# A decoder layer on eight cores: another order for the last stage, its own room for each tile's probabilities, and two more products on Pool

## The chip, the cores and the metric

The kernel runs on the eight cores of one Trainium2 chip. Each core takes 16 of the 128 sequences and computes the whole layer for them; the cores share nothing but copies of the mask and the weights. The metric is device time in microseconds of the slowest core, lower is better. Each core has TensorE (PE in the profile; its weight loads are PEld), VectorE (DVE), ScalarE (ACT), GpSimd (POOL, called Pool here) and SyncE (SP), which here only issues DMAs. TensorE writes into eight PSUM banks, which VectorE and ScalarE read and Pool cannot.

## What is computed

```python
# x: (128, 64, 128), ctx: (128, 64, 128)
x = layernorm(x + mamba(x))
x = layernorm(x + cross_attention(x, ctx, ctx, mask))     # 16 heads of 8
x = layernorm(x + tanh(((x @ W1) @ W2) @ W3 + bias))

def mamba(x):
    raw, gate = split(x @ W_in)                           # 256 channels each
    h = silu(causal_conv(raw, 4 taps) + conv_b)
    ts, B, C = split(h @ W_x)                             # 64, 16 and 16 columns
    dt = softplus(ts @ W_dt + b_dt)
    state = exp(dt * A) * state + dt * B * h              # along the sequence, 16 states a channel
    y = sum over states of state * C  +  h * D
    return (y * silu(gate)) @ W_out
```

## The kernel before

**Groups and tiles.** A core's 16 sequences form two groups (g = 0, 1) of eight, 512 rows each. Row-wise work (normalisations, attention) cuts a group into four tiles of 128 rows (two sequences). Part "a" of a group is its first two tiles, part "b" the other two.

**The scan.** The recurrence of one group takes 16 steps, 32 in all. A step s covers 32 channels times 4 states twice (128 partitions, two halves of 512 columns). For a step, ScalarE makes exp(dt A) into PSUM (L711), Pool makes dbu = (dt h) times B (L1238, 128x1024), VectorE runs two scans (L989), and then the states are multiplied by C: on VectorE (L997, with C in PSUM) or, for the steps that the table POOL_C lists, on Pool (L1246, with C in SBUF). TensorE adds the products up over the states into y (L661). dbu has three buffers and the states six. Pool's program runs dbu of step s+1 and then, if step s-1 is in POOL_C, its product. What a step needs on all partitions (dt, u = dt h, B, C) is spread by DMAs on SP's queue, in a fixed order: `spread_dt`, `spread_u`, `spread_b`, `spread_c`.

**Before the first step** VectorE computes the first two dbu without a DMA: h spread by TensorE times B (`early_inputs`, L965), then times dt (`early_dbu`). `step_sizes(0, 0)` (L956) finishes dt of the first 128 channels, from which SP spreads dt and u.

**Fitting the rest in.** The work of TensorE besides the scan stands in a table, WORK: for each step a list of (name, group, bank). Entry 33 is everything that is left after the scan, the last stage. Names: `y1` is the second half of y; `outp` its output projection plus x; `x1tr` the transposes of the normalised rows; `qT` the queries; `sc0` to `sc3` the scores of a tile (two banks); `pt0` to `pt7` transposes of the probabilities, two to a tile; `pv0` to `pv3` probabilities times values; `atr` and `wo` the attention output; `x2tr` and `ffn` the feed-forward. A suffix a or b names the part. A bank is written only when its previous content has been read. KEEP_WARM puts idle matmuls on a zero tile (`warm`, L469) ahead of a named piece, BEGUN starts later sums early. ScalarE's, VectorE's and Pool's orders are written out by hand.

**The last stage** finishes group 0 (attention output of its last tile, second and third normalisation, feed-forward) and does all of group 1 after y. On VectorE `less_maxima` (L1046 and L1051) subtracts each row's maximum from the scores into `pr`, which has two buffers; ScalarE takes exponentials in place (L769) and copies the transposes to `prT` (L699), which has three; `divide` (L1059, L1060) divides by the sum; `add_residual` (L1029), `statistics` (L1008 to L1014) and `normalise` (L1021) follow. Pool takes the power -0.5 of the variances (`deviation`, L1279), normalises rows of group 0 (L1271) and adds group 0's feed-forward to x2 (L1258). The output of group 0 and of parts a and b of group 1 is stored in this order.

## Time and profile before

| | us |
|---|---|
| median of three runs | 197.94 (197.78 to 198.91) |
| the profiled execution: its own time | 198.1 |
| its span, core 4, the slowest (the others 191.5 to 196.5) | 196.6 |
| busy of the span: PE / DVE / ACT / POOL | 154.1 / 159.8 / 103.9 / 133.7 |
| mean granted TensorE clock of core 4 (of the others 0.758 to 0.912) | 0.759 |
| from gating the second half of y (148.66) to the end of the span | 47.9 |

The span runs from the first instruction of the core to its last; about 1.5 us of the execution's time lie around it. A row of a timeline is: start in us, duration in us, engine, source line, operation, what it writes and reads with shapes, a count when alike instructions are merged, and in brackets how long the engine stood idle before and what it waited for. A row of a windows view gives busy time of each engine in a stretch with the number of instructions, then the mean granted TensorE clock as a share of 2.4 GHz, the share of the DMA engines, and GB/s.

### The profile page before, as it was taken

What the parts mean: (1) busy time and instruction counts of PE and PEld (TensorE: products, weight loads), DVE (VectorE), ACT (ScalarE), POOL (GpSimd) and SP (SyncE); (2) the same over time, 40 slices, a digit from 0 to 9 for tenths busy, and PEclk for the clock granted to TensorE, in tenths of its full rate; (3) what the DMA queues carried; (4) which work ended last, traced back from release to release, by engine and by line L of the source; (5) the groups of instructions that cost most, each with busy time, mean ns of one, the idle gap of its engine ahead of it and who ended that gap; (6) DMA issues with size and microseconds to landing.
All of it is one profiled execution on the core that took longest, in us unless ns stands there. A gap on an engine that the chain in (4) does not pass through costs nothing.

```text
span 196.6 us, 3294 instructions; the slowest of 8 cores (191.5 to 196.6 us)
## 1 busy us (share of the span) xinstructions
PE 154.1 (78%) x838; PEld 69.4 (35%) x843; DVE 159.8 (81%) x253; ACT 103.9 (53%) x165; POOL 133.7 (68%) x83
## 2 busy tenths in 40 slices
PE   6999999996397596769459997978777889986650
...
GB/s 91 237 11 13 128 182 213 205 226 212 158 152 0 32 229 234 170 23 83 271 212 92 2 0 0 3 7 23 27 2 0 2 0 3 0 3 0 19 61 30
DMA packets 15872, 16.49 MB, mean 84 GB/s; under 512 B 4839, under 2 KB 9646, under 8 KB 15854
## 3 DMA queue, kind: packets, MB, share of 16 engines
...
q14 instruction: 11, 0.09, 0.2%
...
## 4 chain that ended last, share of the span: by engine, by line
PE 34%; DVE 25%; issue 13%; SPq 9%; POOL 6%; DMA 5%; ACT 5%; DVEq 1%; POOLq 0%; ACTq 0%
DVE st L989 10%; SPq L305 8%; PE ps L661 5%; DVE st L997 4%; PE ps L457 3%; DMA u_rep<-u 3%; DMA b_rep<-bc_rows 3%; PE ps L606 3%; PE ps L429 3%; PE ps L599 3%; POOL dbu L1238 2%; PE ps L451 2%; PE ps L617 2%; DVE prT L941 2%; PE ps L535 2%
## 5 line engine op out<-in xcount | busy, mean ns | idle before, releaser
L989 DVE TENSOR_TENSOR_SCAN st<-ps,dbu 128x512 f32<-128x512 f32 x64 | 74.7, 1207 | 2.6 <-ACT ps L711 1.7
L1238 POOL TENSOR_TENSOR dbu<-u_rep,b_rep 128x1024 f32<-128x1024 f32 x30 | 70.2, 2362 | 5.7 <-DMA u_rep<-u 5.7
L711 ACT ACTIVATE ps<-dt_rep,a_rep 128x504 f32<-128x504 f32 x60 | 40.6, 683 | 23.0 <-DVE st L989 22.3
L661 PE MATMUL ps<-st,ysel 128*32 128x512 f32 x128 | 30.6, 782 | 6.0 <-POOL st L1246 3.3
L1246 POOL TENSOR_TENSOR st<-st,c_rep 128x1024 f32<-128x1024 f32 x12 | 28.3, 2358 | 6.2 <-DVE st L989 6.2
L997 DVE TENSOR_TENSOR st<-st,ps 128x1024 f32<-128x1024 f32 x19 | 22.7, 1194 | 0.0
L1279 POOL TENSOR_TENSOR rstd<-var_eps,minus_half 128x2 f32<-128x2 f32 (+1 forms) x9 | 7.3, 811 | 21.9 <-DVE var_eps L1014 21.9
L699 ACT ACTIVATE prT<-ps 128x512 f32<-128x512 f32 x16 | 9.1, 596 | 11.5 <-PE ps L606 11.4
L606 PE MATMUL ps<-ident,pr 128*128 128x128 f32 x64 | 10.5, 307 | 3.8 <-DVE att L1060 3.8
L661 PEld LDWEIGHTS ps<-st,ysel 128*32 128x32 f32 x128 | 4.1, 119 | 24.5 <-issue 24.3
L617 PE MATMUL ps<-v_bd,prT 128*64 128x18 f32 x256 | 9.8, 220 | 2.3 <-ACT prT L699 1.9
L1046 DVE TENSOR_REDUCE nmax<-ps 128x16 f32<-128x1024 f32 x8 | 9.7, 1216 | 2.2 <-PE ps L599 2.2
L769 ACT ACTIVATE pr<-pr 128x1024 f32<-128x1024 f32 x8 | 8.4, 1054 | 5.7 <-DVE pr L1051 5.7
L617 PEld LDWEIGHTS ps<-v_bd,prT 128*64 128x64 f32 x256 | 9.1, 151 | 6.0 <-issue 5.9
L606 PEld LDWEIGHTS ps<-ident,pr 128*128 128x128 f32 x64 | 7.8, 152 | 8.6 <-issue 8.5
L599 PE MATMUL ps<-k_bd,qT 64*64 64x512 f32 x64 | 10.3, 720 | 0.3 <-ACT qT L791 0.3
L531 PE MATMUL ps<-h,w_x 128*96 128x512 f32 x8 | 5.9, 831 | 5.9 <-DVE h L950 5.2
L1051 DVE TENSOR_TENSOR pr<-ps,nmax 128x1024 f32<-128x1024 f32 x8 | 9.8, 1224 | 0.8
L720 ACT ACTIVATE ps<-c_rep 128x512 f32<-128x512 f32 x15 | 8.9, 591 | 2.1 <-DVE st L997 2.1
L1258 POOL TENSOR_TENSOR f<-x,f 128x512 f32<-128x512 f32 x1 | 1.3, 1267 | 12.5 <-ACT f L784 12.5
L514 PE MATMUL ps<-xTp,w_conv 128*128 128x512 f32 x16 | 9.0, 714 | 0.0
L1285 POOL TENSOR_TENSOR dbu<-dbu,b_rep 128x512 f32<-128x512 f32 x2 | 2.5, 1268 | 9.4 <-ACT dbu L699 9.4
...
## 6 DMA issues: line engine op xcount, KB each, us to landing
...
```

Of the source, the lines that this page charges most:

```text
L305: sp.dma_start(dst[:, half * NG // 2 + j, :], src[j * C32:(j + 1) * C32, half, :].unsqueeze(1).to_broadcast([C32, N4, R])).then_inc(loaded ...
L599: last = mm(banks[half][b * S:(b + 1) * S, :], qT[heads, (2 * c + b) * S:(2 * c + b + 1) * S], k_bd[heads, 2 * c + b, :, :], start=False, ...
L606: last = nc.tensor.transpose(bank[:, i * P:(i + 1) * P], pr[:, c // 2 % 2, c % 2, i * P:(i + 1) * P], ident[:, :])
L617: last = mm(bank[b * S:(b + 1) * S, pair * 2 * VW:(pair + 1) * 2 * VW], src[:, (pair % 4) * P + b * S:(pair % 4) * P + (b + 1) * S], v_bd[ ...
L661: last = mm(ps[j * C32:(j + 1) * C32, Y_BANK, :], ysel[:, :], st[:, states(s), c * R:(c + 1) * R], start=False, stop=q == NQ - 1, skip_gro ...
L711: A(da[:, c, :].rearrange("p (b s) -> p b s", b=NB)[:, :, 1:], src.rearrange("p (b s) -> p b s", b=NB)[:, :, 1:], ACT.Exp, scale=a_rep[:, ...
L989: V.tensor_tensor_scan(st[:, states(s), c * R:(c + 1) * R], da[:, c, :], dbu[:, s % NDB, c * R:(c + 1) * R], 0.0, ALU.mult, ALU.add).then_ ...
L997: V.tensor_tensor(both, both, ps[:, C_BANK, :].unsqueeze(1).to_broadcast([P, 2, R]), ALU.mult).then_inc(cs_ready, 1)
L1046: V.tensor_reduce(nmax[:, i % 2, :], src, AX.X, ALU.max, negate=True).then_inc(max_ready, 1)
L1051: read_out(V.tensor_tensor(pr[:, i % 2, :, :].rearrange("p c (h s) -> p (c h) s", s=S), src, nmax[:, i % 2, :].unsqueeze(2).to_broadcast([ ...
L1238: Q.tensor_tensor(dbu[:, s % NDB, :].rearrange("p (c r) -> p c r", c=2), u_rep[:, first:first + 2, :], b_rep[:, q, :].unsqueeze(1).to_broa ...
L1246: Q.tensor_tensor(both, both, c_rep[:, q, :].unsqueeze(1).to_broadcast([P, 2, R]), ALU.mult).then_inc(cs_pool, 1)
```

## The change

- POOL_C gets steps 3 and 23: 14 of 32 C products on Pool. The very last product (second half of step 31, on VectorE) is done in two halves of its rows, TensorE adds each, and the gating of the second half of y is done in parts a and b, with `outp` a waiting for a's gating only.
- `step_sizes(0, 0)` stands ahead of `early_inputs(0)`.
- The probabilities of group 1 get room of their own for every tile, in `u_rep` and, transposed, in `dt_rep`, which the scan has finished with; x2 of group 1 goes to `b_rep`. The waits for free buffers fall away for group 1.
- Entry 33 of WORK has another order and other banks. ScalarE and VectorE follow: all four tiles' maxima first, the last tile's in two halves, then four divisions.
- `pv` waits for each of its two transposes separately.
- f + x2 of group 0 moves from Pool to VectorE, the third normalisation of group 0 from Pool to ScalarE (`normalise`, as scale and shift, with a small `shift` made on VectorE). Normalisations of part a stand between the two steps of the statistics of part b.
- The zero tile is 128 columns wide, read four times over; KEEP_WARM has 12 idle matmuls instead of 21.

```diff
-    POOL_C = (6, 9, 12, 15, 17, 19, 21, 22, 25, 27, 29, 30)
+    POOL_C = (3, 6, 9, 12, 15, 17, 19, 21, 22, 23, 25, 27, 29, 30)
...
-             ("qTa", 1, 3), ("sc0", 1, 4), ("qTb", 1, 6), ("sc1", 1, 0), ("x2tr", 0, 7), ("sc2", 1, 4), ("pt0", 1, 2), ("pt1", 1, 3),
+             ("sc0", 1, 4), ("qTb", 1, 6), ("sc1", 1, 0), ("sc2", 1, 2), ("pt0", 1, 6), ("pt1", 1, 7), ("sc3", 1, 4),
...
-    KEEP_WARM = {("raw0", 0): ("raw0", 0, 1), ("sc1", 0): ("pt0", 0, 3), ("pv0", 0): ("pv0", 0, 3), ("pv1", 0): ("pv1", 0, 3), ("pv2", 0): ("pv2", 0, 3),
-                 ("pv3", 0): ("pv3", 0, 4), ("atrb", 1): ("atrb", 1, 2), ("x2trb", 1): ("x2trb", 1, 2)}
-
-    BEGUN = {("pt6", 0): ((1, "outpa"), (1, "outpb")), ("atrb", 1): ((1, "ffna"),), ("x2trb", 1): ((1, "ffnb"),)}
+    KEEP_WARM = {("raw0", 0): ("raw0", 0, 2), ("pv1", 0): ("pv1", 0, 2), ("pv2", 0): ("pv2", 0, 2), ("pv3", 0): ("pv3", 0, 4),
+                 ("x2tra", 1): ("x2tra", 1, 2)}
+
+    BEGUN = {("pt6", 0): ((1, "outpa"), (1, "outpb")), ("x2tra", 1): ((1, "ffna"), (1, "ffnb"))}
...
-        warm = sb("warm", [P, R], BF16)
+        warm = sb("warm", [P, P], BF16)
...
+        def probs(g, i):
+            return pr[:, i % 2, :, :] if g < G - 1 else u_rep[:, 2 * i:2 * i + 2, :]
+        def probs_t(g, j):
+            return prT[:, j % 3, :] if g < G - 1 else dt_rep[:, j, :]
...
-                    released(pe, "y1", g)
+                    if part == "a":
+                        pe.wait_ge(y_gated, 1)
+                    else:
+                        released(pe, "y1", g)
...
             exp_probs(1, 0)
-            copy("x2tr", 0, x2T[:, :])
+            exp_probs(1, 1)
             copy_probs(1, 0)
-            exp_probs(1, 1)
+            exp_probs(1, 2)
             copy_probs(1, 1)
-            exp_probs(1, 2)
+            exp_probs(1, 3)
             copy_probs(1, 2)
-            exp_probs(1, 3)
-            tanh_ffn(0)
             copy_probs(1, 3)
             copy_rows("atr", 1, "a", attT)
+            copy("x2tr", 0, x2T[:, :])
             copy_rows("atr", 1, "b", attT)
+            tanh_ffn(0)
...
+            act.wait_ge(shift_ready, 1)
+            for part in "ab":
+                last = normalise(part)
+            last.then_inc(o_ready[""], 1)
...
+            step_sizes(0, 0)
             early_inputs(0)
-            step_sizes(0, 0)
             step_inputs(0, 0)
...
-            divide(1, 0)
-            less_maxima(1, 3)
-            add_ffn_bias()
-            divide(1, 1)
-            divide(1, 2)
-            dve.wait_ge(r3_ready, 1)
-            statistics(2, f)
-            divide(1, 3)
+            less_maxima(1, 3, (slice(0, 1), slice(1, 2)))
+            for i in range(NP):
+                divide(1, i)
             add_residual(1, "a")
             statistics(1, x1[:, 1, :, :], "a")
-            normalise(1, x1[:, 1, :, :], x2, x2_ready, "a")
+            add_ffn_bias()
             add_residual(1, "b")
-            statistics(1, x1[:, 1, :, :], "b")
-            normalise(1, x1[:, 1, :, :], x2, x2_ready, "b")
+            statistics(1, x1[:, 1, :, :], "b", lambda: normalise(1, x1[:, 1, :, :], x2_last, x2_ready, "a"))
+            dve.wait_ge(f_ready, 1)
+            V.tensor_tensor(f[:, :, :], x2[:, :, :], f[:, :, :], ALU.add).then_inc(f_summed, 1)
+            normalise(1, x1[:, 1, :, :], x2_last, x2_ready, "b")
+            dve.wait_ge(f_summed, 1)
+            statistics(2, f)
             add_ffn("a")
-            statistics(3, f1, "a")
-            normalise(3, f1, o[:, 1, :, :], o_ready["a"], "a")
+            statistics(3, f1, "a", output_shift)
             add_ffn("b")
-            statistics(3, f1, "b")
+            statistics(3, f1, "b", lambda: normalise(3, f1, o[:, 1, :, :], o_ready["a"], "a"))
...
-            add_ffn(0)
+            deviation(1, "a")
+            deviation(1, "b")
             deviation(2)
-            deviation(1, "a")
-            normalise(2, f, o[:, 0, :, :], o_ready[""])
-            deviation(1, "b")
```

How the change moves instructions, at three places. VectorE before, in the last stage, from the maxima of group 1's tiles (nmax, then pr) over the divisions (rden, att) to the statistics of f:

```order
L1046 TENSOR_REDUCE nmax<-ps 128x16
L1051 TENSOR_TENSOR pr<-ps,nmax 128x1024
...
L1059 RECIPROCAL rden<-ps 128x16
L1060 TENSOR_TENSOR att<-ps,rden 128x128
L1046 TENSOR_REDUCE nmax<-ps 128x16
L1051 TENSOR_TENSOR pr<-ps,nmax 128x1024
L1034 TENSOR_TENSOR f<-ps,ffn_rep 128x512
```

The same place of VectorE now, from the third tile's maxima to the residual of part a (L1079):

```order
L1101 TENSOR_REDUCE nmax<-ps 128x16
L1103 TENSOR_TENSOR u_rep<-ps,nmax 128x1024
L1101 TENSOR_REDUCE nmax<-ps 128x8
L1103 TENSOR_TENSOR u_rep<-ps,nmax 128x512
...
L1113 RECIPROCAL rden<-ps 128x16
L1114 TENSOR_TENSOR att<-ps,rden 128x128
...
L1079 TENSOR_TENSOR x<-ps,x 128x256
```

Three tiles' maxima and one division stood ahead of the fourth tile; now the fourth follows at once, in halves, and the four divisions come behind it.

TensorE before, in the last stage, from the scores of tile 1 (L590, L599) over x2tr of group 0 (L429) to pv of tile 0 (L617) and ffn of group 0 (L457):

```order
L590 MATMUL ps<-maskneg,identb 128x512 x2
L599 MATMUL ps<-k_bd,qT 64x512 x4
L429 MATMUL ps<-ident,x 128x128 x4
L590 MATMUL ps<-maskneg,identb 128x512 x2
L599 MATMUL ps<-k_bd,qT 64x512 x4
L606 MATMUL ps<-ident,pr 128x128 x8
L590 MATMUL ps<-maskneg,identb 128x512 x2
L599 MATMUL ps<-k_bd,qT 64x512 x4
L617 MATMUL ps<-v_bd,prT 64x18 x16
L606 MATMUL ps<-ident,pr 128x128 x8
L457 MATMUL ps<-w_ffn,x2T 128x128 x4
```

TensorE now, from the last pt pair (L628) to wob and the beginnings of the last ffn (L461); L448 are transposes, L476 products with weights:

```order
L628 MATMUL ps<-ident,u_rep 128x128 x8
L639 MATMUL ps<-v_bd,dt_rep 64x18 x16
L448 MATMUL ps<-ident,att 128x128 x2
L639 MATMUL ps<-v_bd,dt_rep 64x18 x16
L476 MATMUL ps<-wT,attT 128x128 x2
L448 MATMUL ps<-ident,x 128x128 x4
L448 MATMUL ps<-ident,att 128x128 x2
L476 MATMUL ps<-w_ffn,x2T 128x128 x4
L476 MATMUL ps<-wT,attT 128x128 x2
L435 MATMUL ps<-warm 128x512 x2
L461 MATMUL ps<-ffn_rep,ones 128x256 x2
```

The transposes x2tr and the product ffn of group 0 left their places among the scores and pv and now stand behind woa, the latter ahead of wob.

Pool in the first group's scan before, from dbu of steps 2 and 3 over u of the second half (L1254) to dbu of steps 9 to 11 behind the product of step 6 (L1246):

```order
L1238 TENSOR_TENSOR dbu<-u_rep,b_rep 128x1024 x2
L1254 TENSOR_TENSOR u<-dt,h 128x512
L1238 TENSOR_TENSOR dbu<-u_rep,b_rep 128x1024 x5
L1246 TENSOR_TENSOR st<-st,c_rep 128x1024
L1238 TENSOR_TENSOR dbu<-u_rep,b_rep 128x1024 x3
```

and now:

```order
L1297 TENSOR_TENSOR dbu<-u_rep,b_rep 128x1024 x2
L1313 TENSOR_TENSOR u<-dt,h 128x512
L1297 TENSOR_TENSOR dbu<-u_rep,b_rep 128x1024 x2
L1305 TENSOR_TENSOR st<-st,c_rep 128x1024
L1297 TENSOR_TENSOR dbu<-u_rep,b_rep 128x1024 x3
L1305 TENSOR_TENSOR st<-st,c_rep 128x1024
```

The product of step 3 stands ahead of dbu of steps 6 to 8.

## Rows read from the trace of the kernel before

**Rows 1.** Page, part 5: a C product on VectorE, busy us, mean ns, idle.
```profile
L997 DVE TENSOR_TENSOR st<-st,ps 128x1024 f32<-128x1024 f32 x19 | 22.7, 1194 | 0.0
```

**Rows 2.** Windows, core 4: first group's scan, last stage; PE, PEld, DVE, ACT, POOL busy.
```profile
39.90:85.63 45.73, 32.40 (x152) 9.91 (x150) 45.38 (x43) 33.02 (x55) 44.35 (x22) 0.71 0.62 149
157.00:178.00 21.00, 18.21 (x190) 11.14 (x189) 13.13 (x25) 10.69 (x17) 6.66 (x7) 0.84 0.01 2
```

**Rows 3.** Timeline, head: start, us, engine, line: the zero tile, an idle matmul.
```profile
1.24 0.48 DVE L1110 MEMSET warm<- 128x512 bf16 x1 [1.24 <-PEq L1330]
...
6.52 0.39 PE L469 MATMUL ps<-warm 128*128 128x512 bf16 x1
```

**Rows 4.** Timeline, before the first step: h times B; Abs of the second dt.
```profile
21.14 0.69 DVE L965 TENSOR_TENSOR dbu<-ps,b_rep 128x512 f32<-128x512 f32 x1 [0.76 <-PE ps L499]
...
30.28 0.60 ACT L747 ACTIVATE dt<-ps 128x512 f32<-128x512 f32 x1 [0.61 <-PE ps L535]
```

**Rows 5.** Timeline, first group: Pool's u and product 15, VectorE's statistics.
```profile
38.68 1.27 POOL L1254 TENSOR_TENSOR u<-dt,h 128x512 f32<-128x512 f32 x1
...
83.27 2.36 POOL L1246 TENSOR_TENSOR st<-st,c_rep 128x1024 f32<-128x1024 f32 x1
...
93.03 0.89 DVE L1008 BATCH_NORM_STATS2 stats<-ps 128x6 f32<-128x128 f32 x4 [1.86 <-PE ps L451]
```

**Rows 6.** Timeline, second group: Pool's dbu 25 to 27, VectorE's scan 26.
```profile
114.38 7.04 POOL L1238 TENSOR_TENSOR dbu<-u_rep,b_rep 128x1024 f32<-128x1024 f32 x3
...
122.99 2.33 DVE L989 TENSOR_TENSOR_SCAN st<-ps,dbu 128x512 f32<-128x512 f32 x2
```

**Rows 7.** Windows, core 0, four us of the second group's scan.
```profile
126.00:130.00 4.00, 4.00 (x12) 0.51 (x11) 3.90 (x5) 2.26 (x4) 1.92 (x2) 0.50 0.00 0
```

**Rows 8.** Timeline of VectorE, last stage.
```profile
148.66 0.69 DVE L1004 TENSOR_TENSOR yg<-ps,sg 128x512 f32<-128x512 f32 x1 [0.91 <-PE ps L661]
...
159.36 1.23 DVE L1046 TENSOR_REDUCE nmax<-ps 128x16 f32<-128x1024 f32 x1 [1.70 <-PE ps L599]
...
164.88 1.23 DVE L1046 TENSOR_REDUCE nmax<-ps 128x16 f32<-128x1024 f32 x1 [0.47 <-PE ps L599]
...
172.09 0.68 DVE L1034 TENSOR_TENSOR f<-ps,ffn_rep 128x512 f32<-128x512 f32 x1
...
177.22 0.87 DVE L1008 BATCH_NORM_STATS2 stats<-f 128x6 f32<-128x128 f32 x4 [0.75 <-POOL f L1258]
...
179.74 0.42 DVE L1029 TENSOR_TENSOR x<-ps,x 128x256 f32<-128x256 f32 x1
...
182.36 0.77 DVE L1021 TENSOR_SCALAR x<-x,mv,rstd 128x128 f32<-128x128 f32 x2 [0.95 <-POOL rstd L1279]
...
186.18 0.60 DVE L1021 TENSOR_SCALAR x<-x,mv,rstd 128x128 f32<-128x128 f32 x2 [1.55 <-POOL rstd L1279]
...
193.77 0.60 DVE L1021 TENSOR_SCALAR ctx_in<-x,mv,rstd 128x128 f32<-128x128 f32 x2 [1.24 <-POOL rstd L1279]
```

**Rows 9.** Timeline of TensorE, last stage: x2tr, pt pair, pv, ffn of group 0.
```profile
162.28 0.72 PE L429 MATMUL ps<-ident,x 128*128 128x128 f32 x4 [0.56 <-POOL x L1271]
...
164.68 1.27 PE L606 MATMUL ps<-ident,pr 128*128 128x128 f32 x8
...
167.63 1.26 PE L617 MATMUL ps<-v_bd,prT 128*64 128x18 f32 x32
...
169.92 1.24 PE L457 MATMUL ps<-w_ffn,x2T 128*128 128x128 f32 x8
```

**Rows 10.** Timeline of ScalarE, last stage: exponentials of a tile, two copies.
```profile
162.01 1.06 ACT L769 ACTIVATE pr<-pr 128x1024 f32<-128x1024 f32 x1 [1.46 <-DVE pr L1051]
...
165.53 1.12 ACT L699 ACTIVATE prT<-ps 128x512 f32<-128x512 f32 x2 [1.83 <-PE ps L606]
```

**Rows 11.** Timeline of Pool, last stage: deviation of f, normalisation of group 0.
```profile
179.02 1.03 POOL L1279 TENSOR_TENSOR rstd<-var_eps,minus_half 128x4 f32<-128x4 f32 x1 [1.91 <-DVE var_eps L1014]
...
182.25 3.14 POOL L1271 TENSOR_SCALAR ctx_in<-f,mv,rstd 128x128 f32<-128x128 f32 x4
```

More of the change, by code:

```diff
@@ L416, in _, with warm_up @@
             mm = nc.tensor.matmul
+            def warm_up(bank):
+                mm(bank, warm[:, :], warm[:, :].unsqueeze(1).to_broadcast([P, NP, P]), start=True, stop=True)
             def claim(name, g):
@@ L791, in copy_rows, with normalise @@
                 read_out(A(dst[:, rows_in(part)], src[:, rows_in(part)], func, **kw), name + part, g)
+            def normalise(part):
+                for i in PARTS[part]:
+                    last = A(o[:, 0, i, :], f[:, i, :], ACT.Identity, bias=shift[:, i:i + 1], scale=rstd[:, 2, i:i + 1])
+                return last
             def query(g, part=""):
@@ L998, in times_c, with gate_y @@
                                 ALU.mult).then_inc(cs_ready, 1)
-            def gate_y(g, half):
+            def gate_y(g, half, part=""):
                 released(dve, f"gate{half}", g)
```

115 lines of the change are left out of this document (74 added, 41 removed), and 6 rows, old and new, of the table WORK.

## The prediction

> **What bounds the kernel now.** I read the profile in three passes: the page for the two prices of a C product, then busy time by stretches, then each engine's timeline around the places that the diff touches. All times are core 4's, the slowest, whose span of 196.6 us belongs to an execution of 198.1 us.
>
> In the first group's scan, VectorE is busy 45.38 of 45.73 us and Pool 44.35 [rows 2]. Both are full, and Pool has 1.38 us of idle time there. A product of a step's states with C costs VectorE 1.19 us [rows 1] and Pool 2.36 [rows 5]. At the end of that group VectorE waits 1.86 us for TensorE's output projection, at 93.03 [rows 5]. In the second group Pool runs ahead: its dbu products of steps 25 to 27 are done by 121.42, and VectorE starts the scan of step 26 at 122.99 [rows 6].
>
> The last stage runs from the gating of the second half of y at 148.66 to the last normalisation, 193.77 plus 0.60 [rows 8]. No engine is full over it. From 157 to 178 TensorE is busiest, 18.21 of 21 us, VectorE 13.13 [rows 2]. What sets the end is who stands ahead of whom: TensorE waits 0.56 us for Pool's normalised x2 of group 0 with the scores of tile 2 behind it [rows 9], VectorE therefore 0.47 us at 164.88, and VectorE waits 1.55 us for Pool's deviation at 186.18 [rows 8], because Pool is in a normalisation of 3.14 us for group 0 [rows 11].
>
> **The change, part by part.** (Times of the last stage are first given as if the scan ended when it does now.)
>
> *Head.* The memset of the warm tile shrinks to a quarter of its columns, from 0.48 us [rows 3], and TensorE's first matmul waits for it: at best 0.36 us earlier, at worst nothing (if x then lands last). One idle matmul of 0.39 us [rows 3] is added ahead of raw0, where a wait takes most of it; at worst all of it counts. I take -0.2, bounds -0.36 and +0.39.
>
> *dt ahead of h times B.* Now dt stands behind a product of 0.69 us that itself waits 0.76 us for TensorE [rows 4]; dt, its two spreads and the transfers of u behind them on SP's queue move up by 0.7 to 1.0 us. But scan step 2 needs ScalarE's exponentials, which stand behind the Abs at 30.28 that waits for TensorE's dt1 [rows 4], and Pool's u of the second half, with every later dbu behind it, waits for VectorE until 38.68 [rows 5]. Neither hangs on the first transfers. I take 0; with that cover gone the gain would be 1.0, so the bounds are -1.0 and 0. h times B comes 0.7 later and is wanted only after TensorE's dtrep.
>
> *Step 3's C product goes to Pool.* Pool gets 2.36 us more in a stretch with 1.38 us idle, so its product of step 15, now at 83.27 [rows 5], ends about 0.95 later. Behind it are y of the second half, the gating, the projection, and then VectorE's statistics at 93.03. VectorE's own 1.19 us are no gain, since it waits there anyway. I take +0.9; the bounds are -1.19 (Pool's lateness never reaches the path) and +2.36 (its idle gaps stay).
>
> *Step 23's C product goes to Pool.* VectorE loses 1.11 us (1.19 less the overlap of neighbours). Pool's dbu 26 ends at 114.38 plus two thirds of 7.04 plus 2.36, which is 121.4; scan 26 would start at 122.99 - 1.1 = 121.9 [rows 6]. That just fits. On TensorE y of step 23 waits for Pool until 119.1 with the scores of tile 2 behind it, about 1.2 us later than now; VectorE wants them after scan 26, later than 124. I take -1.1, bounds -1.19 and 0.
>
> *Fewer idle matmuls* (21 before, 12 after, not counting the first eight). Cost 0. The cover is VectorE's scan: on core 0 TensorE ran at a granted 0.50 (the 1.2 GHz level) from 126 to 130, busy all 4.00 us, and VectorE was still busy 3.90 [rows 7]. Without cover see the last rival.
>
> *Last stage, entry.* The last C product and the gating in halves let TensorE start on one half while VectorE does the other. A gating of 0.69 becomes 0.42 before TensorE may start (0.42 is the addition of two tiles at 179.74 [rows 8]), the halves of y save about 0.3, VectorE's serial statistics keep the 0.6, and the new order of x1tr and qT gives 0.1 back. First maxima at 158.9 instead of 159.36 [rows 8]: -0.5, bounds 0 and -0.7.
>
> *Four tiles of softmax on VectorE.* x2tr of group 0 leaves its place (0.56 wait and 0.72 work [rows 9]), and the division of tile 0, with the wait for its pv, goes behind the fourth tile. Each tile costs maxima of 1.23 and a subtraction as long, about 2.5 with issue; four make 10.0, and the halves of the last add 0.35 by my estimate. So the last subtraction ends at 169.2, where the operation behind it now starts at 172.09 [rows 8].
>
> *TensorE and ScalarE.* With own room nothing waits for a pv to free a buffer. The second maxima start now at 164.88 - 0.47 - 2.5 = 161.9 [rows 8], so sc1 ends 0.15 ahead of that and, 0.5 earlier, at 161.3. From there TensorE has: sc2 and sc3 at 1.8 each (163.0 to 164.75 now, between its row at 162.28 and VectorE's at 164.88), four pairs of pt at 1.2 (rows of 1.27 that overlap by 0.1), four pv at 1.2, atra 0.4, woa 0.7 [rows 9]. That is 14.3, to 175.6. ScalarE needs 1.06 + 1.12 = 2.2 per tile [rows 10], less than TensorE's 2.4, so it feeds in time. Residual a starts at 175.7, now 179.74 [rows 8]: -4.0.
>
> *To x2.* x2tr of group 0 (0.7), its copy (0.6), ffn of group 0 (1.2) and wob (0.7), with two hand-overs of 0.15, now stand between woa and residual b: 179.2. From a residual to its normalisation takes 182.36 - 179.74 = 2.62 [rows 8]. Here the normalisation of a (0.6) and f + x2 (0.68, formerly on Pool) lie in it, partly in the wait for Pool, so x2 b starts at 182.2; now 186.18: -4.0.
>
> *The end.* x2 b to 182.8. Statistics of f take 1.80 to Pool's start (177.22 to 179.02) and Pool 1.03 [rows 8, 11]: 185.6. VectorE meanwhile adds ffn a and takes its first statistics, then makes the shift (0.2), ends a's statistics (0.55), adds b (0.42), takes statistics (0.5), normalises a (0.6), ends b's (0.55): 188.5. Pool's deviation and hand-overs (0.95) make the last normalisation start at 189.45, now 193.77 [rows 8]: -4.3. The four normalising activations on ScalarE lie beside this; each is shorter than half its 1.12 for two copies [rows 10].
>
> A port that both engines use can lengthen this. VectorE's normalisation of two tiles took 0.77 at 182.36, while Pool was in its 3.14, and 0.60 at 193.77 with Pool idle [rows 8, 11]: 0.17. f + x2 would meet Pool's deviation for b; by the row that is at most 0.2. The Trainium skill (SBUF — State Buffer, section Who interferes with whom) says that a VectorE instruction with two SBUF inputs and a Pool instruction that reads SBUF lock each other out for a whole instruction. By that rule Pool's deviation starts when f + x2 ends, 0.5 later, and the sum would be 193.7.
>
> **Sum.** -0.2 + 0 + 0.9 - 1.1 - 4.3 = -4.7 against the profiled 198.1, so 193.4. The median of the runs shown, 197.94, lies 0.16 lower: 193.2.
>
> **Rivals.**
> *Both products pay.* Pool's lateness in the first group is absorbed and VectorE gains 1.1 there too: 193.2 - 2.0 = 191.2. For it: VectorE is full in rows 2. Against: so is Pool. 0.12.
> *Pool is dearer.* Its 1.38 us of gaps are waits for scans and stay, +1.4, and the margin of 0.5 at scan 26 is missed, +1.1: 195.7. For it: the margin is thin. 0.13.
> *Lock-out.* Pool's deviation for b, wanted from 181.35 on, starts only when f + x2 ends (0.68 from 181.15), 0.5 later: 193.7. For it: the 0.17 above. Against: that is no whole instruction. 0.10.
> *The stage is reordered, not shortened.* The work put behind woa returns on the path to residual b, ffn of group 0 runs at the 1.2 GHz level, and x2 b gains 2 instead of 4: 195.3. For it: all three stand ahead of wob in TensorE's order. Against: the waits named above are gone. 0.10.
> *Half clock (slower than before).* With idle matmuls gone TensorE's list of 14.3 us runs at a granted 0.50 instead of 0.84 [rows 2]: 14.3 x 0.68 = 9.7, so 202.9; it decides from 6.9 us of that list on. For it: core 0's stretch at 0.50 [rows 7]. Against: 18.21 busy of 21 [rows 2], and the new list has fewer gaps. The Trainium skill (TensorE: Matmul & The Clock Gate, section What's actually happening) says that the throttled state is the default and activity releases it, which speaks against removing idle matmuls. 0.05.
>
> **Chances.** The forecast, 192 to 194.8, 0.47; the rivals as given; 0.03 for other delays. The range 191.2 to 195.8 leaves out the half clock, the others' tails, under 2 in 10. A measurement here tells about 1% (2 us) from no change. Faster by over 1% (below 196.0): the forecast, both products, the lock-out and most of the two cases near 195.5, 0.85; within 1% 0.09; slower 0.06.
>
> **What would show it.** Statistics of outp of group 0 about 0.7 later than 93.03; first to last scan no more than 0.5 shorter; first maxima to residual a about 16.8 us instead of 20.4; the last subtraction followed by divisions without a score in between; residual a to the last normalisation 13.8 instead of 14.0. It is wrong if Pool has new idle time before step 15, if VectorE waits for dbu at scan 26, or if the granted clock between maxima and residual is near 0.5.

## The result, and the profile after

| | before, us | changed, us |
|---|---|---|
| median (6 executions each) | 197.86 (195.46 to 200.98) | 191.10 (187.54 to 193.0) |
| profiled execution, its slowest core's span | 198.1, 196.6 | 191.29, 189.8 |

The medians are 6.8 us apart, where 4.7 were forecast; 191.1 lies 0.1 below the range. The ratio is 0.9535, with a 95% interval of 0.9398 to 0.9672: faster. Ratios and their intervals, here and below, compare the fast executions alone, those within 1.5% of the kernel's fastest and without a die that is over 1% longer at a lower clock, while the times given for a kernel are medians of all its executions.

The page of the changed kernel, slowest core (core 2); the last numbers of a group are busy us, mean ns of one, and the idle time ahead of it with what ended it:

```profile
span 189.8 us, 3278 instructions; the slowest of 8 cores (183.2 to 189.8 us)
...
PE 148.4 (78%) x836; PEld 66.1 (35%) x836; DVE 158.1 (83%) x257; ACT 104.6 (55%) x169; POOL 134.2 (71%) x80
...
L1028 DVE TENSOR_TENSOR_SCAN st<-ps,dbu 128x512 f32<-128x512 f32 x64 | 74.8, 1209 | 4.4 <-POOL dbu L1297 2.7
...
L1305 POOL TENSOR_TENSOR st<-st,c_rep 128x1024 f32<-128x1024 f32 x14 | 33.0, 2358 | 1.7 <-DVE st L1028 1.6
...
L1036 DVE TENSOR_TENSOR st<-st,ps 128x1024 f32<-128x1024 f32 x17 | 20.3, 1195 | 0.0
```

Pool has taken two products more, 14 at 2358 ns, with 1.7 us of idle time ahead of them, and VectorE has 17 whole ones left; their prices are those of [rows 1, 5]. VectorE is busy 1.7 us less than before, in a span 6.8 us shorter: it is mostly waiting that has gone. Span and mean granted TensorE clock of some cores of the same execution:

```profile
core 2: 189.8 us, clock 0.780
core 3: 188.1 us, clock 0.791
...
core 6: 183.2 us, clock 0.904
```

Cores 2 and 3 are at a granted 0.81 (between the two levels of 0.50, 1.2 GHz, and 1.00, 2.4 GHz) from about 43 us on, and take 5.5 and 3.8 us longer than the median of the other six, 184.3. The durations of the forecast came from core 4 of the kernel before, which went to 0.81 at about 12 us. So both have to be read. The table below takes core 2 of the kernel before, since core 4 was at 0.50 for part of its last stage (shown further down). VectorE of core 2, from the first two maxima of group 0 to the last normalisation (start, duration, engine, line, operation, what it writes and reads, and the idle time before):

```profile
106.27 1.20 DVE L1101 TENSOR_REDUCE nmax<-ps 128x16 f32<-128x1024 f32 x1
...
113.19 1.20 DVE L1101 TENSOR_REDUCE nmax<-ps 128x16 f32<-128x1024 f32 x1
...
145.70 0.76 DVE L1044 TENSOR_TENSOR yg<-ps,sg 128x256 f32<-128x256 f32 x2 [0.57 <-PE ps L686]
...
155.55 1.22 DVE L1101 TENSOR_REDUCE nmax<-ps 128x16 f32<-128x1024 f32 x1 [1.74 <-PE ps L621]
...
172.52 0.42 DVE L1079 TENSOR_TENSOR x<-ps,x 128x256 f32<-128x256 f32 x1 [0.21 <-PE ps L476]
...
175.94 0.69 DVE L1084 TENSOR_TENSOR f<-ps,ffn_rep 128x512 f32<-128x512 f32 x1 [1.75 <-PE ps L476]
176.55 0.41 DVE L1079 TENSOR_TENSOR x<-ps,x 128x256 f32<-128x256 f32 x1
...
186.96 0.60 DVE L1071 TENSOR_SCALAR ctx_in<-x,mv,rstd 128x128 f32<-128x128 f32 x2 [0.95 <-POOL rstd L1334]
```

And core 6, at full clock, over the last stage:

```profile
143.56 0.76 DVE L1044 TENSOR_TENSOR yg<-ps,sg 128x256 f32<-128x256 f32 x2 [0.38 <-PE ps L686]
...
151.80 1.23 DVE L1101 TENSOR_REDUCE nmax<-ps 128x16 f32<-128x1024 f32 x1 [0.23 <-PE ps L621]
...
161.36 0.69 DVE L1103 TENSOR_TENSOR u_rep<-ps,nmax 128x512 f32<-128x512 f32 x1
...
162.99 0.26 DVE L1113 RECIPROCAL rden<-ps 128x16 f32<-128x16 f32 x1 [0.38 <-PE ps L639]
...
165.06 0.26 DVE L1113 RECIPROCAL rden<-ps 128x16 f32<-128x16 f32 x1 [1.41 <-PE ps L639]
...
166.47 0.26 DVE L1113 RECIPROCAL rden<-ps 128x16 f32<-128x16 f32 x1 [0.76 <-PE ps L639]
...
167.04 0.42 DVE L1079 TENSOR_TENSOR x<-ps,x 128x256 f32<-128x256 f32 x1
...
171.93 0.69 DVE L1251 TENSOR_TENSOR f<-x,f 128x512 f32<-128x512 f32 x1
...
180.46 0.60 DVE L1071 TENSOR_SCALAR ctx_in<-x,mv,rstd 128x128 f32<-128x128 f32 x2 [0.94 <-POOL rstd L1334]
```

The same marks on core 6 of the kernel before (its core 2 needed 9.06, 21.25 and 13.48 us between them):

```profile
146.70 0.69 DVE L1004 TENSOR_TENSOR yg<-ps,sg 128x512 f32<-128x512 f32 x1 [0.71 <-PE ps L661]
...
155.38 1.23 DVE L1046 TENSOR_REDUCE nmax<-ps 128x16 f32<-128x1024 f32 x1 [0.76 <-PE ps L599]
...
175.28 0.42 DVE L1029 TENSOR_TENSOR x<-ps,x 128x256 f32<-128x256 f32 x1
...
189.52 0.60 DVE L1021 TENSOR_SCALAR ctx_in<-x,mv,rstd 128x128 f32<-128x128 f32 x2 [1.24 <-POOL rstd L1279]
```

| VectorE, us between starts | forecast | 0.81: core 2 before, after | full clock: core 6 before, after |
|---|---|---|---|
| gating to first maxima | 0.5 less | 9.06, 9.85 | 8.68, 8.24 |
| first maxima to residual a | 20.4 to 16.8 | 21.25, 16.97 | 19.90, 15.24 |
| residual a to the last normalisation | 14.0 to 13.8 | 13.48, 14.44 | 14.24, 13.42 |
| sum | 45.1 to 40.8 | 43.79, 41.26 | 42.82, 36.90 |

The four divisions now stand behind the last subtraction (161.36), and the last three wait for TensorE's pv (0.38, 1.41, 0.76 us). On core 2 TensorE was at 0.50 from 151 to 155, which puts 1.2 us into its gating to first maxima: core 3, at 0.81 throughout that stretch, took 8.70.

TensorE: second scores, woa, ffn of group 0 and wob on core 2, and the first two of these on core 6:

```profile
156.60 1.29 PE L621 MATMUL ps<-k_bd,qT 64*64 64x512 f32 x8
...
171.39 1.02 PE L476 MATMUL ps<-wT,attT 128*128 128x128 f32 x4
...
174.11 1.73 PE L476 MATMUL ps<-w_ffn,x2T 128*128 128x128 f32 x8 [0.41 <-ACT x2T L725]
175.66 0.71 PE L476 MATMUL ps<-wT,attT 128*128 128x128 f32 x4
```

```profile
152.66 1.09 PE L621 MATMUL ps<-k_bd,qT 64*64 64x512 f32 x8
...
166.22 0.71 PE L476 MATMUL ps<-wT,attT 128*128 128x128 f32 x4
```

From the start of the second scores to that of woa is 14.8 us on core 2 and 13.6 on core 6. On core 2 TensorE has no gap there; it is the bound. wob (175.66) stands behind ffn of group 0 (174.11, 1.73 us), and VectorE waits 1.75 us for that ffn ahead of the bias at 175.94, with residual b behind it.

### The profile page after: what moved, and what is told of

Read it like the earlier page. It is cut to its first block, busy times and chain, and to the rows that moved or that the text cites. A ratio compares the mean times of both kernels' runs of the same rounds, so it can differ in the third digit from the quotient of the medians.

```text
span 189.8 us, 3278 instructions; the slowest of 8 cores (183.2 to 189.8 us)
## 1 busy us (share of the span) xinstructions
PE 148.4 (78%) x836; PEld 66.1 (35%) x836; DVE 158.1 (83%) x257; ACT 104.6 (55%) x169; POOL 134.2 (71%) x80
## 4 chain that ended last, share of the span: by engine, by line
PE 33%; issue 15%; POOL 15%; DVE 13%; DMA 9%; SPq 8%; ACT 5%; DVEq 1%; POOLq 0%; ACTq 0%
POOL dbu L1297 9%; DMA u_rep<-u 9%; SPq L321 7%; PE ps L621 4%; PE ps L686 4%; POOL st L1305 4%; PE ps L628 3%; DVE st L1028 3%; PE ps L639 3%; PE ps L435 2%; PE ps L476 2%; PE ps L612 2%; PE ps L470 2%; PE ps L554 2%; PE ps L448 2%
## 5 line engine op out<-in xcount | busy, mean ns | idle before, releaser
L686 PE MATMUL ps<-st,ysel 128*32 128x512 f32 (+1 forms) x130 | 33.3, 789 | 13.0 <-POOL st L1305 10.0
L1305 POOL TENSOR_TENSOR st<-st,c_rep 128x1024 f32<-128x1024 f32 x14 | 33.0, 2358 | 1.7 <-DVE st L1028 1.6
L1101 DVE TENSOR_REDUCE nmax<-ps 128x16 f32<-128x1024 f32 (+1 forms) x9 | 9.8, 1091 | 1.7 <-PE ps L621 1.7
L435 PE MATMUL ps<-warm 128*128 128x512 bf16 x20 | 7.3, 496 | 2.1 <-DVE warm L1168 1.5
L725 ACT ACTIVATE prT<-ps 128x512 f32<-128x512 f32 x8 | 4.6, 597 | 7.8 <-PE ps L628 7.8
L669 PE MATMUL ps<-h,skip 128*128 128x512 f32 x8 | 5.6, 794 | 3.6 <-DVE yg L1044 3.6
L980 DVE SCALAR_TENSOR_TENSOR prT<-ps,vec,prT 128x488 f32<-128x488 f32 (+2 forms) x6 | 4.3, 732 | 2.8 <-ACT prT L755 2.4
L448 PE MATMUL ps<-ident,x 128*128 128x128 f32 x12 | 3.2, 406 | 4.3 <-DVE x L1071 4.3
L470 PEld LDWEIGHTS ps<-w_out,yg 128*128 128x128 f32 x32 | 5.5, 246 | 2.4 <-issue 2.3
L612 PE MATMUL ps<-maskneg,identb 128*128 128x512 bf16 x16 | 6.3, 485 | 0.0
L470 PE MATMUL ps<-w_out,yg 128*128 128x128 f32 x32 | 5.5, 330 | 0.7 <-DVE yg L1044 0.7
```

The lines of the kernel that those rows point to most:

```text
L435: mm(bank, warm[:, :], warm[:, :].unsqueeze(1).to_broadcast([P, NP, P]), start=True, stop=True)
L470: last = mm(bank[:, i * D:(i + 1) * D], yg[:, c, i * P:(i + 1) * P], w_out[:, c, :], start=False, stop=c == NH2 - 1, skip_group_check=True)
L612: mm(banks[half], identb[:, :], maskneg[:, :].unsqueeze(1).to_broadcast([P, HP, S]), start=True, stop=False, skip_group_check=True)
L686: last = mm(ps[j * C32:(j + 1) * C32, Y_BANK, cols], ysel[:, :], st[:, states(s), c * R + cols.start:c * R + cols.stop], start=False, stop ...
L1101: V.tensor_reduce(top, src, AX.X, ALU.max, negate=True).then_inc(max_ready, 1)
L1305: Q.tensor_tensor(both, both, c_rep[:, q, :].unsqueeze(1).to_broadcast([P, 2, R]), ALU.mult).then_inc(cs_pool, 1)
```

## The experiments

Every execution lists span and mean clock of each core. "Fallen" below is a core with a mean clock of 0.75 or less.

**The products.** e1:

```diff
-    POOL_C = (6, 9, 12, 15, 17, 19, 21, 22, 25, 27, 29, 30)
+    POOL_C = (3, 6, 9, 12, 15, 17, 19, 21, 22, 23, 25, 27, 29, 30)
```

> The kernel before with one edit: steps 3 and 23 have their C product on Pool. As predicted: the end moves by +0.9 (step 3) and -1.1 (step 23), -0.2 in all; Pool's product of step 15 ends about 0.9 us later and the statistics of outp of group 0 start about 0.7 later, and the wait of VectorE there grows; first to second maxima of group 0 are 1.1 us closer. Rival 1, both products pay: -2.0, the statistics start earlier by about 1. Rival 2, Pool is dearer: +1.4 in the first group and VectorE waits for dbu at the scan of step 26: +1 or more.

196.26 against 199.80, ratio 0.9789 (0.9739 to 0.9838): more than either theory of a gain. But 11 of 96 cores were fallen, and 20 of 104 of the kernel before. By executions that is 5 of 12 (median 198.5) and 11 of 13 (199.9); those without a fallen core had a median of 196.0 (seven) and 196.7 (two). What fallen means, in two cores of this one execution (windows: start and end, length, then busy PE, PEld, DVE, ACT, POOL with counts, granted clock, DMA share, GB/s; core 0, then core 1):

```profile
168.00:172.00 4.00, 3.06 (x50) 2.63 (x50) 2.47 (x5) 2.61 (x5) 0.00 (x0) 0.81 0.00 0
172.00:176.00 4.00, 3.03 (x61) 2.79 (x60) 1.80 (x11) 2.41 (x5) 1.27 (x1) 0.91 0.02 4
176.00:180.00 4.00, 3.32 (x34) 2.12 (x31) 2.03 (x11) 0.38 (x1) 1.90 (x3) 1.00 0.00 0
```

```profile
168.00:172.00 4.00, 3.06 (x60) 2.78 (x62) 2.07 (x4) 2.61 (x5) 0.00 (x0) 0.81 0.02 4
172.00:176.00 4.00, 3.15 (x28) 2.71 (x25) 1.97 (x12) 1.90 (x5) 1.41 (x2) 0.50 0.00 0
176.00:180.00 4.00, 3.90 (x39) 2.99 (x39) 1.19 (x4) 0.12 (x1) 0.89 (x1) 0.50 0.00 0
```

Up to 170 both ran the same rows, 0.5 us apart and with durations equal within 0.01 us. Then core 0 rose to 1.00 and core 1 fell to 0.50 and stayed there: first maxima to residual a took 23.7 us instead of 21.3, and its span was 196.3 instead of 193.0. TensorE of core 1 had waited before x2tr and before each pv, as that of core 0 had:

```profile
159.13 0.72 PE L429 MATMUL ps<-ident,x 128*128 128x128 f32 x4 [1.20 <-POOL x L1271]
...
171.33 1.50 PE L617 MATMUL ps<-v_bd,prT 128*64 128x18 f32 x32 [0.94 <-ACT prT L699]
...
176.10 1.90 PE L617 MATMUL ps<-v_bd,prT 128*64 128x18 f32 x32 [0.94 <-ACT prT L699]
```

**Those waits filled.** e7 is the kernel before with this added to KEEP_WARM:

```diff
+ ("x2tr", 0): ("x2tr", 0, 3), ("pv2", 1): ("pv2", 1, 3), ("pv3", 1): ("pv3", 1, 3)
```

> The kernel before with three idle matmuls each ahead of x2tr of group 0, pv2 and pv3 of group 1, where TensorE waits 1.2, 0.94 and 0.97 us. Theory: those gaps let the clock of TensorE fall to a granted 0.50 for the rest of the last stage on some cores (in the kernel with both products on Pool two cores fell at 172, behind the second gap, and needed 23.7 us from first maxima to residual a and 3.4 us more in all than a core that did not fall), and this is what the change takes away besides the waits; then no core here has a mean clock below 0.75 or a span above 196, and the median is 2 to 3 us lower than that of before. Rival: the fall has nothing to do with the gaps; then as many cores as before (42 of 104) are at 0.75 or below and the time is the same, or up to 1 us longer by the idle matmuls.

197.67 against 199.93; ratio 0.9941 (0.9887 to 0.9996). Of 88 cores none was fallen, and of the kernel before beside it 17 of 104. The same windows, core 2 of e7:

```profile
172.00:176.00 4.00, 3.84 (x49) 2.69 (x47) 0.77 (x4) 3.04 (x6) 1.27 (x1) 0.89 0.00 0
176.00:180.00 4.00, 3.40 (x43) 2.17 (x42) 2.83 (x18) 0.66 (x3) 1.03 (x1) 1.00 0.00 0
```

So filling the waits takes these falls away, those that last to the end of the stage; four cores of e7's profile still took 10.4 to 10.9 us from gating to first maxima, as core 4 of the kernel before did. What filling is worth depends on how many come: over the comparisons with the kernel before, 34 of its executions had a fallen core, with a median of 199.9, and 26 at mixed clocks had none, 197.5.

e18 is e7 again, and e17 has both products besides, on one chip.

> The kernel before with TensorE's waits in the last stage filled, again, as the reference of e17: 2 to 2.5 us faster than the kernel before where most cores are at 0.81 (197.7 against 199.9 the first time); 0 to 0.5 where all are at full clock.

> The kernel before with TensorE's waits in the last stage filled (as e7) and steps 3 and 23 on Pool (as e1). If the products themselves are worth what the marks of e1 say, it is 0.3 to 1.0 us faster than e18 (predicted: 0.2). Rival: the products are worth the 3.5 us of e1, through Pool or VectorE; then it is 3 us faster than e18. Neither has cores at a mean clock of 0.75 or less.

Here falls were rare (3 of 184 cores of the kernel before), and filling did nothing: 197.46 against 197.85, ratio 1.00 (0.9943 to 1.0057). With the products it is 196.04, ratio 0.9977 (0.9929 to 1.0025). No core of either is fallen. The medians of the two are 1.4 us apart, but the ratios do not tell them from each other or from the kernel before: what the products are worth here is 1.4 at most and not shown to be more than nothing, and most of the 3.5 of e1 was falls that did not come. Some of the 1.4 can be of that kind too: four cores of e18's profile needed 10.4 to 10.9 us from gating to first maxima, none of e17's more than 9.1. Why the products lessen falls at waits that stay as they were is open.

Which of the two pays, by VectorE's first two maxima of group 0 in the kernel before, core 2:

```profile
105.81 1.23 DVE L1046 TENSOR_REDUCE nmax<-ps 128x16 f32<-128x1024 f32 x1 [0.56 <-PE ps L599]
...
113.87 1.22 DVE L1046 TENSOR_REDUCE nmax<-ps 128x16 f32<-128x1024 f32 x1
```

8.06 us apart, and 6.92 in the changed kernel: step 23 gives 1.14.

**Step 3 alone.** e9 and e14 are one kernel on two chips, e13 the changed kernel beside e14:

```diff
-    POOL_C = (3, 6, 9, 12, 15, 17, 19, 21, 22, 23, 25, 27, 29, 30)
+    POOL_C = (6, 9, 12, 15, 17, 19, 21, 22, 23, 25, 27, 29, 30)
```

> The changed kernel with the C product of step 3 back on VectorE (23 stays on Pool). As predicted (+0.9 for step 3 on Pool): 0.9 us faster than the changed kernel; from Pool's u of the second half (the one behind dt1) to the first maxima of group 0 on a core at 0.81 68.95 becomes 67.6, as in the kernel before, and on a core at full clock 68.5 becomes 68. Rival, the product of step 3 pays by itself: 0.5 to 1.2 us slower.

> The changed kernel with the C product of step 3 back on VectorE. As predicted 0.9 faster than e13. Rival, the product pays: 0.5 to 1.2 slower (the first run of this kernel was at 189.7, its neighbours with the product on Pool at 189.1 and 189.2). Third: within 0.3, because the clock of TensorE around the output projection of group 0 (84 to 100) moves the first maxima by more than the product does.

> The changed kernel as the reference of this call. On a chip at full clock 188 to 189 against 196.4 of before (-7.5: from Pool's u of the second half to the last normalisation 144.3 against 151); on a chip with most cores at 0.81 193 against 200.

e14 and e13: 192.97 both. e9, on a chip where every core was at full clock: 189.68, and its neighbours with the product on Pool 189.08 (e12) and 189.23 (e10). From Pool's u to the last normalisation, five cores of e14 at 0.81 need 146.7 to 146.9 us and two of e13 147.5, as if the product cost 0.7; cores at full clock need 145.4 to 145.8 in e9 and 143.9 to 144.6 in e12, as if it gave 1.0. One stretch in the first group says why: from gating the second half of y to the statistics of its projection. Core 2 of the kernel before, core 4 of the same execution (the core of the forecast), and core 4 of e13:

```profile
87.76:90.61 2.85, 2.85 (x20) 2.62 (x19) 2.85 (x5) 0.69 (x1) 2.85 (x2) 0.81 0.13 22
```

```profile
88.25:93.03 4.78, 4.78 (x22) 3.75 (x22) 2.93 (x4) 2.70 (x5) 4.32 (x2) 0.58 0.30 71
```

```profile
87.42:91.58 4.16, 4.16 (x21) 3.13 (x21) 2.93 (x5) 2.09 (x4) 4.16 (x3) 0.64 0.27 32
```

It takes 2.85 us where TensorE keeps its level and 3.4 to 5.1 where TensorE is at 0.50 in it or just ahead of it. That was so on one core of eight in e14, on all four at 0.81 in e13, on six of eight in e9 and on four of eight in e12. So the two signs go with these falls, as the third expectation of e14 had it, and the product itself is worth about nothing: on most cores it moves that gating from 49.6 to 50.0 us behind Pool's u, and 0.35 comes back at the entry of the last stage and 0.13 after residual a. Core 7 of e5, at 0.81 with the product and without such a fall, needs 146.76, as the five of e14 do. VectorE loses the 1.11 that it saves, since its scans now wait for Pool's dbu (2.7 us in all on core 2 of the changed kernel, of which 0.57 at 48 and 0.79 at 78 us; core 2 of the kernel before waited 0.3). Whether the product changes how often these falls come is not shown.

**dt ahead, and idle matmuls.** e2 is the kernel before with `step_sizes(0, 0)` ahead of `early_inputs(0)`; e6 the changed kernel with one idle matmul ahead of raw0; e4 with those of group 0 and the head as they were (19 idle matmuls in all, not the 20 that its expectation names).

> The kernel before with one edit: dt of the first 128 channels ahead of h times B. As predicted: 0 (ScalarE's Abs waits for TensorE and Pool's u of the second half waits for VectorE). Rival, read from the two traces: the transfers of u land 0.6 us earlier, Pool's dbu of step 3 and its u both start 0.6 earlier, and Pool's product of step 15 ends 0.6 earlier; the end then comes 0.5 to 1.0 us earlier.

> The changed kernel with one idle matmul ahead of raw0, as before, not two. As predicted: at most 0.4 us, either way. Rival: the head's activity is what keeps cores from falling to 0.81 at 10 to 14 us after the start; then this kernel has that fall on most cores (as the kernel with 20 idle matmuls had, on all 8), and the changed kernel beside it has not.

> The changed kernel with the idle matmuls ahead of raw0, pt0, pv0, pv1 and pv2 of group 0 as they were (20 in all, not 12, of 128x512 each). As predicted: 0 against the changed kernel, beside VectorE's scan. Rival: fewer idle matmuls are why fewer cores of the changed kernel are at a granted 0.81 (2 of 8 in its profile, 4 in that of before); this kernel then has as many limited cores as the kernel before, and is 2 to 4 us slower than the changed kernel (191 to 193 instead of 187.5 to 191).

e2: 198.97 against 199.80, with cores at full clock 192.7 against 192.1: the times show nothing. Pool's u of the second half, though, starts at a median of 38.1 us on the 64 profiled cores at 0.81 that have dt ahead, and at 38.6 on the 30 that have not (38.5 to 40.7 in e3, which has the new head without the order); that those 0.5 us reach the end is not shown. e6: 193.28, and the changed kernel beside it 193.19. e4: 192.47, with cores between 0.75 and 0.85 at 189.8; the changed kernel's such cores took 190.3 (e5) and 189.8 (e13). The idle matmuls are worth nothing that shows, and none of the three sets the fall to 0.81 early in the execution.

**The changed kernel again** (e5), on another chip:

> The changed kernel itself, beside the others of this call and the kernel before. If its many cores at full clock (40 of 56 in its first executions; 24 of 104 of the kernel before in the last comparison) come of the change, then again more than half of its cores show a mean clock above 0.85 and its fastest executions are at 187.5. If they came of the chip or the hour, then about a quarter do, most cores are near 0.78, the median lies near 191.5 to 192.5, and the ratio to before is nearer 0.96.

193.19 against 199.93, ratio 0.9642 (0.9578 to 0.9707). None of its 32 cores had a mean clock above 0.85: the many at full clock the first time (40 of 56) belonged to that occasion, not to the change.

**The last stage alone.** e3 is the changed kernel with POOL_C and the order of dt as before; its head and idle matmuls are the changed ones.

> The changed kernel with POOL_C and the order of dt and h times B as before; what is left is the new last stage and the idle matmuls. As predicted: -4.3 us, from the gating of the second half of y to the last normalisation 45.1 becomes about 40.8. Rival: the price was read on a core at a granted 0.81 and TensorE is the bound of the new stage only there, so that it gains 5.5 to 6 us on a core at full clock (42.8 becomes 36.9) and 2.5 to 4 on a core at 0.81; the time then is 5 to 6 us lower where all cores are at full clock.

193.42 against 199.80, ratio 0.9692 (0.9577 to 0.9808). Gating to last normalisation on the two cores at full clock is 37.2 (42.0 to 42.8 on such cores before, 4.7 to 5.6 less), on three of the six at 0.81 39.5 (43.6 to 43.8 on cores 2 and 3 of before, 4.2 less) and on the other three 40.5 to 41.6.

**Own room.** e10 and e15 let the tiles of group 1 share buffers again, with the waits that this needs (left out here):

```diff
-            return pr[:, i % 2, :, :] if g < G - 1 else u_rep[:, 2 * i:2 * i + 2, :]
+            return pr[:, i % 2, :, :]
...
-            return prT[:, j % 3, :] if g < G - 1 else dt_rep[:, j, :]
+            return prT[:, (g * 2 * NP + j) % 3, :]
```

> The changed kernel, but the probabilities of group 1 share two buffers and their transposes three, as before, with the waits that this needs; order, halves and everything else stay. Theory: own room is what lets TensorE run its list without gaps; the third copied transposition now waits for pv of tile 0, ScalarE and TensorE wait for each other, first maxima to residual a grow from 16.8 (0.81) by 1 to 3 us, and with gaps in TensorE's list some cores fall to a granted 0.50 in it; 1.5 to 4 us slower than the changed kernel. Rival: the order alone does it (four maxima in a row, x2tr and the divisions out of the way), and own room is worth 0 to 0.5.

> The changed kernel with shared buffers for the probabilities of group 1. From the first look (first maxima to residual a 15.5 against 15.24 at full clock, 0.2 to 0.3): own room is worth 0.2 to 0.5 us on a chip at full clock and the order of the work does the rest. Rival, from the waits of the kernel before: 1.5 us or more; on a core at 0.81 the wait may be hidden altogether.

189.23 (all cores at full clock) and 192.75 (e13 beside it 192.97). First maxima to residual a grow from 15.24 to 15.47 at full clock and from 16.78 to 16.88 at 0.81. The whole of gating to last normalisation grows by 0.45 at full clock, from 36.90 to 37.35, and by 0.1 to 0.4 at 0.81. So the order, without own room, makes nearly all of the gain.

**A further step.** e8 puts wob ahead of ffn of group 0, and ScalarE copies in that order (left out here); e12 fills TensorE's waits at the entry; e11 and e16 do both. The last row goes into KEEP_WARM.

```diff
-             ("pv2", 1, 0), ("atra", 1, 1), ("pv3", 1, 2), ("woa", 1, 3), ("x2tr", 0, 6),
-             ("atrb", 1, 7), ("ffn", 0, 5), ("wob", 1, 4), ...
+             ("pv2", 1, 0), ("atra", 1, 1), ("pv3", 1, 2), ("woa", 1, 3), ("atrb", 1, 7),
+             ("x2tr", 0, 6), ("wob", 1, 4), ("ffn", 0, 5), ...
...
-            add_ffn_bias()
             add_residual(1, "b")
             statistics(1, x1[:, 1, :, :], "b", lambda: normalise(1, x1[:, 1, :, :], x2_last, x2_ready, "a"))
-            dve.wait_ge(f_ready, 1)
-            V.tensor_tensor(f[:, :, :], x2[:, :, :], f[:, :, :], ALU.add).then_inc(f_summed, 1)
+            add_ffn_bias()
             normalise(1, x1[:, 1, :, :], x2_last, x2_ready, "b")
+            dve.wait_ge(f_ready, 1)
+            V.tensor_tensor(f[:, :, :], x2[:, :, :], f[:, :, :], ALU.add).then_inc(f_summed, 1)
...
+ ("outpa", 1): ("wo", 0, 2), ("wo", 0): ("wo", 0, 2), ("x1tra", 1): ("x1tra", 1, 1), ("qTa", 1): ("qTa", 1, 2)
```

> A further step from the changed kernel: TensorE takes the transposes atrb and wob ahead of ffn of group 0, ScalarE copies in that order, and VectorE adds residual b and normalises b before it turns to f. At 0.81 wob ends now 1.7 us later than it could (ffn of group 0, 1.73 us, stands ahead of it at 174.11), at full clock about 1.0. Theory: the last stage is bound by that chain, and residual b starts 1 to 2 us earlier and the end comes 1 to 2 us earlier. Rival: VectorE's work behind normalisation b (f + x2 now among it, 0.69) is the bound of the end; then the gain is 0 to 0.5.

> The changed kernel with the same idle matmuls at the entry of the last stage and nothing else. Theory: as many cores as show the fall at 150 to 156 in the changed kernel (four of eight in its second profile, each about 1.0 us later at the first maxima and 2 to 2.5 us in all) no longer do; 193.2 becomes 191.5 to 192.5. Rival: 193.2 or more.

> The kernel with wob first (e8) with idle matmuls also ahead of outp a, wo of group 0, x1tr a and qT a (2, 2, 1, 2), where TensorE waits 0.68, 0.84, 0.4 and 0.62 us at the entry of the last stage. Theory: on cores 0 and 6 of e8 the clock fell from 0.81 to 0.50 at 152 to 155, behind those waits, and again at 173 to 176; those cores were the slowest (189.4 against 187 to 188 for cores without); with the waits filled no core falls at 152, the slowest cores take 188 to 188.5, and the time is 0.5 to 1.2 us lower than that of e8 (192.3). Rival: the idle matmuls stand in front of work and cost what they take (up to 1.0), or the fall comes anyway: 192.3 or more.

> The further step (wob ahead of ffn of group 0, VectorE's f behind normalisation b, idle matmuls at the entry) on the same chip as the changed kernel: 0.7 to 1.2 us faster than e13. Rival: VectorE is full behind normalisation b, and it is within 0.4.

e8: 192.29 where the changed kernel took 193.19. On cores at 0.81 residual b follows residual a after 2.0 to 2.7 us instead of 3.2 to 4.6, and the median of four executions is 0.9 lower: between the theories. From normalisation b to the last deviation VectorE has then one gap, of 0.38 us (core 6). On the chip at full clock e12 is at 189.08 and e11 at 188.02, ratio 0.958 (0.9541 to 0.9618), the kernel before 196.43; with no core at 0.81 there, e12 does not decide what filling alone is worth. e16: 190.69 where the changed kernel took 192.97, the fastest on that chip; how the 2.3 divide between the order and the filling is not shown. What the filling did, in windows of core 6 of e13, then of core 0 of e16:

```profile
148.00:152.00 4.00, 2.88 (x19) 2.17 (x17) 2.81 (x15) 0.77 (x2) 1.40 (x2) 0.81 0.00 0
152.00:156.00 4.00, 3.65 (x14) 1.51 (x14) 2.44 (x13) 1.02 (x3) 1.01 (x1) 0.55 0.01 2
```

```profile
148.00:152.00 4.00, 3.59 (x22) 2.25 (x19) 2.95 (x17) 0.98 (x2) 1.40 (x2) 0.81 0.01 2
152.00:156.00 4.00, 3.97 (x18) 1.62 (x18) 2.99 (x12) 1.03 (x3) 1.34 (x2) 0.81 0.00 0
```

e13's core waited in the first of these, went to 0.50 in the second, and its first maxima came 1.2 us later; with the waits filled it stayed at 0.81. On the cores at 0.81 gating to first maxima is 8.8 on all six of e16, and 9.9 on two of four of e13.

## Why the prediction was wrong

**The sum, stretch by stretch.** Core 4 of the kernel before, from which the forecast's durations came, had TensorE at 0.50 around the projection of group 0 (4.78 us instead of 2.85, above) and again from 150 to 156.5, in the entry of the last stage:

```profile
148.66:159.36 10.70, 8.53 (x37) 6.05 (x38) 6.09 (x28) 1.84 (x4) 2.78 (x4) 0.61 0.00 1
```

Core 2 of the same execution fell in neither and took 9.06 there. The first two pairs of cores below fell in neither place; the last pair are the slowest cores of the two profiled executions:

| us between starts | forecast | 0.81: core 2 before, core 7 of e5 | full clock: core 1 before, core 6 after | slowest: core 4 before, core 2 after |
|---|---|---|---|---|
| Pool's u to first maxima of group 0 (step 3) | +0.9 | 67.63, 68.16 | 67.80, 67.96 | 69.23, 68.97 |
| from there to gating (step 23) | -1.1 | 40.78, 39.39 | 40.60, 39.07 | 40.75, 39.43 |
| gating to residual a | -4.0 | 30.31, 25.49 | 28.48, 23.48 | 31.08, 26.82 |
| residual a to the last normalisation | -0.3 | 13.48, 13.72 | 13.48, 13.42 | 14.03, 14.44 |
| sum of the changes (without the head's -0.2) | -4.5 | -5.4 | -6.4 | -5.4 |

The two slowest cores differ by 1.4 us more ahead of these stretches: Pool's u starts at 37.30 instead of 38.68, on a core that was still at full clock there. 5.4 and 1.4 are the 6.8 us between their spans (196.6 and 189.8). Cores at 0.81 from early on, as in e5, have u at 37.9 to 38.3.

**The steps that failed: "Step 3's C product goes to Pool ... I take +0.9" and "Residual a starts at 175.7, now 179.74: -4.0".** For step 3 the forecast took VectorE's 1.86 us of waiting at 93.03 [rows 5] for a standing wait; it belongs to core 4's fall, and core 2 of the same execution has none. Pool's lateness came as thought (the product of step 15 ends 0.75 later behind u, 0.95 forecast), but without a fall the later stages give it back (146.7 to 146.9 us without the product, 146.76 with it, above), so that the step is worth about 0. Gating to residual a shrank by 4.8 at 0.81 and 5.0 at full clock, not 4.0. The new stretch itself was well priced at 0.81 (first maxima to residual a 16.8); at full clock it takes 15.24, since TensorE needs 13.6 us from the second scores to woa there instead of 14.8. The end gave 0.3 in the forecast, cost 0.2 at 0.81 and gave 0.1 at full clock: its -0.3 was also read against core 4's 14.03. On the chip at full clock the kernels with the new stage (e9, e10, e12) were 6.75 to 7.35 us below the 196.43 of before. The first time, 40 of 56 cores of the changed kernel were at full clock.

**The term that was missing:** falls to 0.50 in the old kernel. Filling the waits of its last stage gave 2.3 in the medians beside e5 (0.6% by the ratio), and from there to e5 it is 4.5 more, 6.7 in all, where hardly a core was at full clock. On the chip of e18 the filling gave nothing. No core of the profiled execution of before was fallen; how many were in the others of the first comparison is not known, so how its 6.8 in the medians divides between clock and falls stays open.

**Half clock.** The rival put it on the changed kernel, by its fewer idle matmuls. Falls to the end of the stage hit the kernel before, whose waits stood there; of 152 cores of the changed kernel 5 fell, of 536 of the kernel before 54. The Trainium skill (TensorE: Matmul & The Clock Gate, section What's actually happening) says that activity releases the throttle; e7 agrees with it, and the place to look was the waits of the last stage, not the idle matmuls of group 0.

**Own room** was named as what frees TensorE ("nothing waits for a pv"); e10 and e15 show that the order does, and own room adds 0.1 to 0.45.

**Right:** idle matmuls at nothing, and dt ahead as far as the times tell; step 23 at -1.1 (1.14), with no stall at the scan of step 26; the entry at -0.5 (0.44 on core 6). Luck: that 4.7 lies near the 5.4 of cores at 0.81, since step 3 was priced too dear, residual a's gain too small and the end's too large, on a core with two falls.

**Lock-out.** Pool's deviations for a and b on core 6 of the changed kernel, the second beside VectorE's f + x2 (171.93, 0.69 us), and then the one for b on core 0 of e8, beside VectorE's bias of f, which reads PSUM:

```profile
168.85 0.72 POOL L1334 TENSOR_TENSOR rstd<-var_eps,minus_half 128x2 f32<-128x2 f32 x1 [11.61 <-DVE var_eps L1064]
172.14 1.04 POOL L1334 TENSOR_TENSOR rstd<-var_eps,minus_half 128x2 f32<-128x2 f32 x1 [2.57 <-DVE var_eps L1064]
```

```profile
177.87 0.70 POOL L1334 TENSOR_TENSOR rstd<-var_eps,minus_half 128x2 f32<-128x2 f32 x1 [2.12 <-DVE var_eps L1064]
```

1.04 us instead of 0.70: f + x2 costs Pool 0.34, more than the 0.2 that was allowed. The Trainium skill (SBUF — State Buffer, section Who interferes with whom) would have Pool begin at the end of f + x2, 172.62, and end at 173.32; it ended at 173.18. Beside an instruction with one operand in PSUM there is nothing, 0.70, which agrees with that rule.
